# A new order of work, shared transposes and a shorter sum at the end in a delta-rule and mixture-of-experts kernel on eight cores

## The chip, the cores and the metric

The kernel runs on the 8 cores of one Trainium2 chip. Each core takes 2 of the 16 sequences and works alone; no data passes between the cores. The metric is the device time in microseconds of the slowest core. A core has a matrix engine (TensorE, PE in the rows), VectorE (DVE), ScalarE (ACT), GpSimd (POOL), and SyncE (SP), which here only issues transfers. Each engine runs its own instructions in their written order and waits for the others by semaphores.

## The reference

The input x is 16 x 512 x 128 (sequences, tokens, width). Two blocks follow each other, each on a layer norm and each added to its input:

```
x = x + attn(layernorm(x))
x = x + ffn(layernorm(x))

attn: k, q, v = short_conv(x @ W.T + b), 16 heads of 8;  beta = sigmoid(x @ Wbeta.T + bbeta)
  k, q normed per head, v = silu(v); b = beta*k, v = beta*v
  per chunk of 64 tokens, with states W_t and W_avg (8 x 8 per head):
    T  = tril(B @ K.T, -1);  U = inv(I + T) @ (V - B @ W_t)
    W_new     = W_t + K.T @ U
    W_avg_new = coef1*W_avg + coef2*W_t + K.T @ (U * w_i)
    O = (Q @ W_avg)*a + (Q @ W_t)*c + (T_mat * (Q @ K.T)) @ U
  o = rmsnorm(O) @ Wout.T + bout
ffn: 8 experts of 176, the best 2 by softmax(x @ gate.T) weighted by their scores,
  y_e = (silu(x @ G_e.T) * (x @ U_e.T)) @ D_e.T;  plus a shared expert of 352
  times sigmoid(x @ shared_gate.T)
```

## The kernel before

A core goes through its 512 tokens in 4 steps (0 to 3) of 128 tokens of both sequences; a step is held as two tiles, j = 0 and 1, of 128 rows. A step does, in this order: layer norm of the input, projections (each product as three matmuls on a high and a low half, lines 599 to 601, called a triple here), convolution, norms of k and q, products of the keys (`cross`, line 495, on GpSimd in steps 1 to 3; TensorE sums them at L650), the triangular solve (`solve`, 30 VectorE instructions, L1228 and L1230, which give X), then the recurrence.

The recurrence is 8 links in a row, four per tile. Link (j, i) makes new values `u` (`new_values`: a transpose of X into the bank ps_a, L676, and products of the state, L682), which ScalarE copies masked into Uh (L988); `w` adds them to the state bank (L691), and VectorE masks that state into Wm (L1248), which the next u reads. `S` is Q by K (L665). `O` is the output of a tile (L711, L717, L726). Its part L726 needs the tile's U spread over the partitions as UX; in steps 1 and 2 GpSimd's `usum` (UF, L1458) goes out to memory (L562) and comes back by four transfers of SP (L574, `spread`).

Then oT (L756) and xout (L765) bring the output back to the width of x; VectorE adds the input (L1293), forms layer norm (`ln2`) and x2n (`xn2`, L1139). The feed-forward stage begins with x2T, the transpose of x2n (L789); in step 3 six matmuls without use stand ahead of it (L786, `LAST_WARM`), seen as 12 rows. Then logits, 15 pairs of gate and up, and six down groups: down0 to down2 are parts 0 to 2 of tile 0, down3 to down5 those of tile 1. Parts 0 and 1 are eight experts, four each (L811, L815), part 2 the shared expert (L819). ScalarE scales each expert's 128 columns by its routing weight into `wsum` (L1041), and `combine` (L516 to L520) adds eight experts, the shared one and the input in five additions: on GpSimd for steps 0 to 2, on VectorE for step 3. SP stores a step's output (L552). Whatever stands behind down0 to down5 of a step on TensorE is the recurrence and output of the next step: the stages overlap, so the feed-forward of step 3 alone stands by itself at the end.

The order is written by hand: the table PLACES gives each item a place in one global list, and each engine takes its own items in that list (`steps`). Matmuls on constants (`keep_warm`, L825) fill 52 places in steps 0 and 1.

Of the kernel before, what the change touches and what calls it, by code (L numbers as in the profile page):

```python
# [160 lines left out]
def per(items, who):  # L161
# [7 lines left out]
    ln1=(3, 22, 153, 263),  # L169
    xn1=(5, 26, 159, 288),  # L170
    split=(6, 16, 19, 167, 168, 318),
    mix=(28, 29, 179, 327),
    prep=(7, 9, 10, 11, 15, 23, 25, 30, 60, 61, 62, 63, 64, 78, 81, 89, 100, 115, 133, 141, 157, 160, 180, 181, 186,
    192, 199, 213, 214, 223, 237, 239, 252, 256, 270, 282, 286, 296, 303, 333, 343, 352, 370, 402, 419, 423, 427,
    441, 465, 483, 496, 508),
    warm=(0, 4, 8, 17, 18, 20, 27, 36, 37, 38, 39, 53, 66, 67, 79, 80, 83, 84, 92, 94, 97, 99, 102, 111, 112, 113,
    114, 118, 120, 121, 123, 124, 125, 126, 138, 140, 151, 154, 164, 193, 194, 196, 208, 209, 210, 211, 219, 255,
    264, 274, 275, 278),
    carry=(1, 65, 130, 312),
    conv=(12, 13, 90, 105, 218, 224, 379, 386),  # L180
    values=(51, 52, 315, 353),
    cross=(31, 32, 33, 34, 35, 41, 42, 43, 44, 45, 46, 47, 48, 49, 50, 54, 55, 56, 57, 58, 70, 71, 75, 76, 86, 91,
    93, 95, 96, 116, 183, 187, 189, 190, 221, 222, 227, 229, 261, 267, 269, 273, 276, 277, 279, 347, 349, 364, 366,
    367, 371, 373, 376, 377, 380, 382, 393, 400, 417, 418),
# [8 lines left out]
    silu=(40, 117, 295, 432),  # L193
    blocks=(98, 145, 161, 259, 306, 426, 461, 495),
    stage=(142, 143, 155, 313, 356, 357, 523, 575),
    usum=(139, 144, 249, 326, 374, 490, 491, 598),
    u=(149, 152, 158, 163, 188, 200, 217, 238, 242, 250, 258, 265, 283, 297, 320, 335, 415, 425, 431, 438, 448, 460,
    469, 480, 536, 542, 545, 550, 560, 568, 579, 592),
    w=(150, 156, 162, 169, 191, 212, 226, 240, 246, 254, 260, 272, 289, 307, 324, 395, 421, 428, 435, 443, 455, 464,
    474, 494, 539, 543, 548, 554, 564, 573, 582),  # L200
    S=(148, 236, 290, 317, 437, 485, 549, 588),
    Z=(205, 234, 244, 253, 284, 299, 358, 436, 449, 463, 493, 547, 556, 583, 600),
    rep=(182, 241, 300, 359, 398, 451, 555, 601),
    spread=(202, 245, 311, 375, 429, 492, 572, 599),
    O=(215, 247, 298, 372, 462, 506, 581, 603),
    osquare=(248, 378, 507, 604),
    osum=(251, 383, 510, 605),
    onorm=(257, 388, 515, 606),
    oT=(262, 403, 533, 610),
    xout=(266, 412, 535, 612),  # L210
    ln2=(268, 413, 537, 613),
    xn2=(271, 414, 538, 615),
    store=(622, 628, 645, 649),
    ffn=(280, 285, 287, 292, 293, 294, 301, 302, 308, 309, 314, 319, 321, 322, 323, 328, 329, 331, 332, 334, 337,
# [1344 lines left out]
```

## Time and profile before

| what | value |
|---|---|
| time, median of 3 runs | 241.39 us (240.73 to 242.84) |
| profiled execution | 243.71 us |
| span of its slowest core, core 6 | 241.9 us |
| spans of the other seven cores | 235.5 to 238.1 us |
| TensorE busy | 209.8 us, 87% |
| VectorE busy | 162.4 us, 67% |
| ScalarE busy | 144.4 us, 60% |
| GpSimd busy | 77.8 us, 32% |

The span runs from the first to the last instruction of a core; the time of an execution is the slowest core's span and some 1.8 us around it. Busy times are of core 6. Waits are read as idle time of an engine before an instruction, with the engine and tile that released it. The clock is TensorE's granted clock as a share of full speed. A row of the timeline joins instructions of one line that follow each other (x12: twelve of them) and gives the time from the first's start to the last's end.

### The profile page before, as it was taken

What the parts mean: (1) busy time and instruction counts of PE and PEld (TensorE: products, weight loads), DVE (VectorE), ACT (ScalarE), POOL (GpSimd) and SP (SyncE); (2) the same over time, 40 slices, a digit from 0 to 9 for tenths busy, and PEclk for the clock granted to TensorE, in tenths of its full rate; (3) what the DMA queues carried; (4) which work ended last, traced back from release to release, by engine and by line L of the source; (5) the groups of instructions that cost most, each with busy time, mean ns of one, the idle gap of its engine ahead of it and who ended that gap; (6) DMA issues with size and microseconds to landing.
All of it is one profiled execution on the core that took longest, in us unless ns stands there. A gap on an engine that the chain in (4) does not pass through costs nothing.

```text
span 241.9 us, 6601 instructions; the slowest of 8 cores (235.5 to 241.9 us)
## 1 busy us (share of the span) xinstructions
PE 209.8 (87%) x2468; PEld 165.7 (69%) x2468; DVE 162.4 (67%) x470; ACT 144.4 (60%) x370; POOL 77.8 (32%) x130
## 2 busy tenths in 40 slices
PE   1856988887889999999999999897999999789891
PEld 0645556643566558898876878695688989589891
DVE  3377799848998668899985569977346631626333
ACT  3374458947447848867799564594454446374342
POOL 5124000194005995220009996000078105500000
PEclk9998999999999999999999999999599999979998
DMA  5994000000000002002000110200000000000000
GB/s 115 296 334 174 0 4 0 0 3 1 3 0 4 3 11 51 0 14 46 0 1 3 33 28 11 68 3 1 0 3 22 5 4 0 0 24 1 0 3 22
DMA packets 6863, 7.80 MB, mean 32 GB/s; under 512 B 2608, under 2 KB 6064, under 8 KB 6576
## 3 DMA queue, kind: packets, MB, share of 16 engines
q1 hardware_dynamic: 6832, 7.38, 10.8%
q8 instruction: 20, 0.33, 0.6%
q14 instruction: 11, 0.09, 0.1%
HBM read 6.07 MB, written 1.31 MB: 30 GB/s over the span
## 4 chain that ended last, share of the span: by engine, by line
PE 46%; ACT 16%; DVE 14%; DMA 10%; issue 8%; SPq 3%; POOL 2%; ACTq 0%; DVEq 0%; POOLq 0%
DMA xin<-in_x 6%; PE ps_f L599 4%; PE ps_prep L650 3%; PE ps_a L682 3%; PE ps_f L825 3%; ACT L866 3%; PE ps_f L600 3%; PE ps_f L601 3%; DMA UX<-u_rows 3%; PE ps_f L815 3%; DVE X L1230 3%; DVE tmp L1228 3%; PE ps_f L811 2%; ACT KTb L978 2%; PE ps_b L665 2%
## 5 line engine op out<-in xcount | busy, mean ns | idle before, releaser
L825 PE MATMUL ps_f<-c_all 128*128 128x256 f32 x104 | 31.1, 436 | 5.4 <-DMA c_all<-in_consts 5.4
L599 PE MATMUL ps_f<-x2T_high,w_low 128*128 128x256 f32 (+1 forms) x106 | 34.2, 323 | 1.1 <-issue 1.0
L1047 ACT ACTIVATE silu<-ps_f 128x256 f32<-128x256 f32 x51 | 19.3, 383 | 18.7 <-PE ps_f L601 16.4
L1351 DVE TENSOR_TENSOR hid<-silu,ps_f 128x256 f32<-128x256 f32 x51 | 21.0, 418 | 13.5 <-ACT silu L1047 11.0
L600 PE MATMUL ps_f<-x2T_low,w_high 128*128 128x256 f32 (+1 forms) x106 | 30.1, 284 | 0.0
L601 PE MATMUL ps_f<-x2T_high,w_high 128*128 128x256 f32 (+1 forms) x106 | 29.9, 282 | 0.0
L1228 DVE TENSOR_TENSOR tmp<-G,X 128x480 f32<-128x480 f32 (+14 forms) x60 | 27.0, 450 | 2.8 <-ACT G L922 1.2
L825 PEld LDWEIGHTS ps_f<-c_all 128*128 128x128 f32 x104 | 21.0, 217 | 9.0 <-DMA c_all<-in_consts 5.4
L866 ACT ACT_TABLE_LOAD x19 | 24.4, 1283 | 4.6 <-DVE want L1093 3.4
L1230 DVE TENSOR_TENSOR X<-X,tmp 128x480 f32<-128x480 f32 (+14 forms) x60 | 26.0, 433 | 1.3
L1041 ACT ACTIVATE wsum<-ps_f,mixw 128x128 f32<-128x128 f32 x63 | 18.1, 371 | 12.1 <-PE ps_f L815 11.3
L599 PEld LDWEIGHTS ps_f<-x2T_high,w_low 128*128 128x128 f32 (+1 forms) x106 | 19.7, 186 | 4.9 <-issue 2.8
L1458 POOL TENSOR_TENSOR UF<-Uh 128x128 f32<-128x128 f32 x8 | 3.8, 479 | 53.1 <-ACT Uh L988 53.1
L600 PEld LDWEIGHTS ps_f<-x2T_low,w_high 128*128 128x128 f32 (+1 forms) x106 | 19.8, 187 | 0.2 <-issue 0.2
L601 PEld LDWEIGHTS ps_f<-x2T_high,w_high 128*128 128x128 f32 (+1 forms) x106 | 19.8, 187 | 0.2
L1177 DVE SCALAR_TENSOR_TENSOR cv<-pre,w_all,cv 128x256 f32<-128x256 f32 x36 | 17.2, 483 | 3.2 <-ACT pre L904 2.4
L495 POOL TENSOR_TENSOR G<-X,K 128x240 f32<-128x240 f32 (+14 forms) x45 | 18.5, 446 | 0.3
L988 ACT ACTIVATE Uh<-ps_a,c_all 64x128 f32<-64x128 f32 x32 | 11.6, 361 | 10.8 <-PE ps_a L682 10.4
L472 POOL TENSOR_SCALAR beta<-beta 128x256 f32<-128x256 f32 x3 | 1.3, 425 | 46.7 <-DVE K L1208 46.7
L815 PE MATMUL ps_f<-w_all,hid 64*128 64x128 f32 x112 | 16.2, 284 | 0.0
L811 PE MATMUL ps_f<-w_all,hid 128*128 128x128 f32 x112 | 15.3, 279 | 0.0
L1248 DVE TENSOR_TENSOR Wm<-ps_w,c_all 128x256 f32<-128x256 f32 x31 | 13.0, 419 | 3.2 <-PE ps_w L691 3.0
(204 smaller groups left out, 472.0 us busy)
## 6 DMA issues: line engine op xcount, KB each, us to landing
whole<-in_split SPq DMA_DIRECT2D x1, 1925.0 KB, 11.8
w_all<-in_weights SPq DMA_DIRECT2D x1, 1216.0 KB, 16.9
UX<-u_rows SPq DMA_DIRECT2D x16, 64.0 KB, 2.3
c_all<-in_consts SPq DMA_DIRECT2D x1, 516.0 KB, 13.1
u_rows<-KTb SPq DMA_DIRECT2D x2, 256.0 KB, 14.9
out_y<-x SPq DMA_DIRECT2D x4, 128.0 KB, 1.7
xin<-in_x SPq DMA_DIRECT2D x1, 384.0 KB, 14.1
whole<-in_split SPq DMA_DIRECT2D x1, 256.0 KB, 3.5
```

Source lines behind the costliest of these rows:

```text
L495: eng.tensor_tensor(G[:, u, OFF[s]:OFF[s] + NCH * m].rearrange("p (c t) -> p c t", c=NCH), Bc[:, :, s + 1:], over(Kc[:, :, s], 2, m), ALU. ...
L599: pe.matmul(o, lhs[1], rhs[0], start=True, stop=False)
L600: pe.matmul(o, lhs[0], rhs[1], start=False, stop=False)
L601: return pe.matmul(o, lhs[0], rhs[0], start=False, stop=True)
L811: pe.matmul(bank[:, e * D:(e + 1) * D], hid[:, PAIRS * part + e, cols], wdown[:, PAIRS * part + e, :], start=e == 0, stop=False, skip_grou ...
L815: mm = pe.matmul(bank[:, e * D:(e + 1) * D], hid[r, E + e, cols], wdown[r, E + PAIRS * part + e, :], start=False, stop=e == PAIRS - 1, ski ...
L825: pe.matmul(ps_f[0][:, 0:2 * P], ident, c_all[:, 0:2 * P], start=True, stop=True)
L866: act.preload_act_table_set(loaded[-1])
L1047: act.activation(silu[:, k % 2, :], bank[:, 0:FREE], ACT.Silu).then_inc(ffn_act, 1)
L1228: solve_chain.step(dve.tensor_tensor(tmp[:, :, :, 0:m], over(Ts, 1, 2), over(Xu[:, :, :, s], 3, m), ALU.mult))
L1230: ins = dve.tensor_tensor(Xu[:, :, :, s + 1:], Xu[:, :, :, s + 1:], tmp[:, :, :, 0:m], ALU.add)
L1351: dve.tensor_tensor(hid[:, k, :], silu[:, k % 2, :], bank[:, 0:FREE], ALU.mult).then_inc(ffn_dve, 1)
```

## The change

Five things change.

1. The wait. In step 2, GpSimd's sum of the last tile (j = 1) waits for x2n of step 3.
2. The last sum. For tile 1 of step 3 ScalarE copies only part 0 (`by_vector`). VectorE (`finish`) adds its four experts and the input in three additions of 256, 128 and 128 columns, then adds the four experts of part 1 and the shared expert of part 2 straight out of their banks with one multiply-add of 128 columns each.
3. The last store goes as two transfers of 64 KB, one per tile; the first waits for tile 0 alone.
4. Values turned once per pair. At link 0 of a tile X is transposed twice, into both halves of ps_a; the links i = 1, 2, 3 have no transpose and add their products to the half i % 2, and Uh is copied from that half.
5. PLACES has new numbers for every kind.

```diff
-    solve=(59, 68, 69, 72, 73, 74, 77, 82, 85, 87, 88, 101, 103, 104, 106, 107, 108, 109, 119, 127, 128, 129, 131,
...
+    solve=(57, 66, 68, 75, 77, 78, 85, 90, 92, 94, 96, 104, 105, 106, 107, 108, 109, 117, 124, 125, 126, 128, 129,
...
+        def by_vector(n, j, part):
+            return n.c == STEPS - 1 and j == NJ - 1 and part > 0
...
             def store(n, u):
-                if n.c == STEPS - 1:
-                    sp.wait_ge(y_last, done(NJ - 1))
-                else:
+                if n.c < STEPS - 1:
                     sp.wait_ge(y_ready, done(n.at(NJ, NJ - 1)))
-                plain(sp)
-                sp.dma_start(out[n.at(1)], x1[:, u]).then_inc(y_out[u], 16)
+                    plain(sp)
+                    sp.dma_start(out[n.at(1)], x1[:, u]).then_inc(y_out[u], 16)
+                    return
+                for j in range(NJ):
+                    sp.wait_ge(y_last, done(j))
+                    plain(sp)
+                    sp.dma_start(out[n.at(1)][:, j:j + 1], x1[:, u, j:j + 1]).then_inc(y_out[u], 16)
...
-                pe.wait_ge(u_sb, done(n.at(LINKS * NJ, c - 1)))
-                mm = pe.transpose(ps_a[:, 0:P], X[:, v, 0, j, :], ident)
+                sub = i % HALVES
+                if i == 0:
+                    pe.wait_ge(u_sb, done(n.at(LINKS * NJ, c - 1)))
+                    for k in range(HALVES):
+                        mm = pe.matmul(ps_a[:, k * P:(k + 1) * P], X[:, v, 0, j, :], ident, start=k == 0, stop=k == HALVES - 1, is_transpose=True,
+                                       skip_group_check=True)
                 if s or c:
                     pe.wait_ge(w_sb, done(n.at(LINKS * NJ, c - 1)))
...
-                        mm = pe.matmul(ps_a[r, 0:P], X[:, v, 1, j, r], Wm[:, c % WSLOTS, b, :], start=False, stop=True,
+                        mm = pe.matmul(ps_a[r, sub * P:(sub + 1) * P], X[:, v, 1, j, r], Wm[:, c % WSLOTS, b, :], start=False, stop=True,
...
-                act.activation(Uh[r, sub, :], ps_a[r, 0:P], ACT.Copy, scale=halfmask[r, sub:sub + 1]).then_inc(u_sb, 1)
+                act.activation(Uh[r, sub, :], ps_a[r, sub * P:(sub + 1) * P], ACT.Copy, scale=halfmask[r, sub:sub + 1]).then_inc(u_sb, 1)
...
                 if who != "act":
+                    return
+                if name == "down" and by_vector(n, k // 3, k % 3):
                     return
...
+            def finish(n, at, u, j):
+                q = len(FFN) - 3
+                dve.wait_ge(ffn_act, done(n.at(per(FFN, "act"), 1 + FB + 3 * j)))
+                dve.wait_ge(mix_ready, done(n.at(1)))
+                w = wsum[:, j % 2]
+                sum_chain.start(at, 4 * j)
+                sum_chain.link(dve.tensor_tensor(w[:, 0:2, :], w[:, 0:2, :], w[:, 2:4, :], ALU.add))
+                sum_chain.link(dve.tensor_tensor(w[:, 0, :], w[:, 0, :], w[:, 1, :], ALU.add))
+                sum_chain.link(dve.tensor_tensor(w[:, 0, :], w[:, 0, :], x1[:, u, j, :], ALU.add))
+                dve.wait_ge(ffn_ps, done(n.at(len(FFN), q + 1)))
+                for e in range(PAIRS, E):
+                    sum_chain.link(dve.scalar_tensor_tensor(out=w[:, 0, :], in0=ps_f[ffn_bank(n, q + 1)][:, (e - PAIRS) * D:(e - PAIRS + 1) * D],
+                                                            scalar=mixw[:, j, e:e + 1], in1=w[:, 0, :], op0=ALU.mult, op1=ALU.add))
+                dve.wait_ge(ffn_ps, done(n.at(len(FFN), q + 2)))
+                dve.scalar_tensor_tensor(out=x1[:, u, j, :], in0=ps_f[ffn_bank(n, q + 2)][:, 0:D], scalar=mixw[:, j, E:E + 1],
+                                         in1=w[:, 0, :], op0=ALU.mult, op1=ALU.add).then_inc(y_last, 1)
...
-                    if FFN[j][0] == "down" and FFN[j][1] % 3 == 2 and m.c == STEPS - 1:
+                    if j == len(FFN) - 1 and m.c == STEPS - 1:
+                        finish(m, m.back(STEPS - 1), u, NJ - 1)
+                    elif FFN[j][0] == "down" and FFN[j][1] % 3 == 2 and m.c == STEPS - 1:
                         combine(dve, sum_chain, m.back(STEPS - 1), u, FFN[j][1] // 3, m)
...
                 elif kind == "ffn" and FFN[j][0] == "down" and FFN[j][1] % 3 == 2 and m.c < STEPS - 1:
+                    if sm == STEPS - 2 and FFN[j][1] // 3 == NJ - 1:
+                        pool.wait_ge(x2n_ready, done(m.at(1, 1)))
                     combine(pool, ffn_chain, m, u, FFN[j][1] // 3)
```

The first listing is TensorE at the end of step 2's recurrence, ahead of step 2's own feed-forward (L811, L815 and L819 are down groups of the step before; after the change L826, L830 and L834; the transpose is L690, the products L697, w L706, xout L780, x2T L804). First before, from the fourth down group to x2T:

```order
L811 MATMUL ps_f1<-w_all,hid 128x128 x4
L815 MATMUL ps_f1<-w_all,hid 128x128 x4
L765 MATMUL ps_b<-w_all,oT 128x128 x2
L676 MATMUL ps_a<-c_all,X 128x128
L682 MATMUL ps_a<-Wm,X 32x128 x2
L691 MATMUL ps_w<-Uh,KTb 32x32 x8
L819 MATMUL ps_f2<-w_all,hid 128x128 x3
L789 MATMUL ps_f0<-c_all,x2n 128x128 x2
```

And after:

```order
L780 MATMUL ps_b<-w_all,oT 128x128 x2
L690 MATMUL ps_a<-c_all,X 128x128 x2
L697 MATMUL ps_a<-Wm,X 32x128 x2
L826 MATMUL ps_f1<-w_all,hid 128x128 x4
L830 MATMUL ps_f1<-w_all,hid 128x128 x4
L706 MATMUL ps_w<-Uh,KTb 32x32 x8
L834 MATMUL ps_f2<-w_all,hid 128x128 x3
L804 MATMUL ps_f0<-c_all,x2n 128x128 x2
```

The xout group and the first u of step 3 moved ahead of down4, which now stands between that u and its w.

The second listing is TensorE at the turn into the feed-forward of step 3 (L756 and after the change L771 are oT; L786 and L801 the six matmuls without use). Before:

```order
L811 MATMUL ps_f0<-w_all,hid 128x128 x4
L815 MATMUL ps_f0<-w_all,hid 128x128 x4
L756 MATMUL ps_b<-c_all,o 128x128 x2
L811 MATMUL ps_f1<-w_all,hid 128x128 x4
L815 MATMUL ps_f1<-w_all,hid 128x128 x4
L765 MATMUL ps_b<-w_all,oT 128x128 x2
L819 MATMUL ps_f2<-w_all,hid 128x128 x3
L786 MATMUL ps_f0<-c_all 128x256 x6
L789 MATMUL ps_f0<-c_all,x2n 128x128 x2
```

And after:

```order
L771 MATMUL ps_b<-c_all,o 128x128 x2
L834 MATMUL ps_f2<-w_all,hid 128x128 x3
L826 MATMUL ps_f0<-w_all,hid 128x128 x4
L830 MATMUL ps_f0<-w_all,hid 128x128 x4
L780 MATMUL ps_b<-w_all,oT 128x128 x2
L826 MATMUL ps_f1<-w_all,hid 128x128 x4
L830 MATMUL ps_f1<-w_all,hid 128x128 x4
L834 MATMUL ps_f2<-w_all,hid 128x128 x3
L801 MATMUL ps_f0<-c_all 128x256 x6
L804 MATMUL ps_f0<-c_all,x2n 128x128 x2
```

oT and xout moved ahead of one more down group each: xout now stands ahead of down4 instead of behind it.

The third listing is GpSimd in the key products of step 3 (L495, with fewer columns each time) and the sums of step 0's feed-forward (L516 to L520). Before:

```order
L495 TENSOR_TENSOR G<-X,K 128x48
L516 TENSOR_TENSOR wsum<-wsum 128x512
L517 TENSOR_TENSOR wsum<-wsum 128x256
L518 TENSOR_TENSOR wsum<-wsum 128x128
L519 TENSOR_TENSOR wsum<-wsum,x1 128x128
L520 TENSOR_TENSOR x1<-wsum 128x128
L495 TENSOR_TENSOR G<-X,K 128x32
L495 TENSOR_TENSOR G<-X,K 128x16
L516 TENSOR_TENSOR wsum<-wsum 128x512
```

And after:

```order
L495 TENSOR_TENSOR G<-X,K 128x48
L495 TENSOR_TENSOR G<-X,K 128x32
L495 TENSOR_TENSOR G<-X,K 128x16
L516 TENSOR_TENSOR wsum<-wsum 128x512
L517 TENSOR_TENSOR wsum<-wsum 128x256
L518 TENSOR_TENSOR wsum<-wsum 128x128
L519 TENSOR_TENSOR wsum<-wsum,x1 128x128
L520 TENSOR_TENSOR x1<-wsum 128x128
L516 TENSOR_TENSOR wsum<-wsum 128x512
```

The two sums moved behind the last products.

## Rows read from the trace of the kernel before

**Rows 1.** Busy time by stretch, core 6: PE, PEld, DVE, ACT, POOL, clock, DMA.

```profile
168.55:210.40 41.85, 40.41 (x563) 34.03 (x563) 19.41 (x57) 19.98 (x54) 16.27 (x26) 0.92 0.02 5
210.40:241.90 31.50, 24.17 (x173) 22.10 (x173) 12.16 (x41) 14.29 (x39) 1.25 (x3) 0.92 0.03 10
```

**Rows 2.** The same view of core 0, between the same two places.

```profile
166.09:205.48 39.39, 37.91 (x562) 32.43 (x563) 19.40 (x57) 19.98 (x54) 16.26 (x26) 1.00 0.02 5
```

**Rows 3.** Waits of PE from 85 to 215 us: total, times, longest.

```profile
PE ps_f L789 <- DVE x2n L1139: 1.4, 3, 1.0
PE ps_b L726 <- DMA UX<-u_rows: 1.4, 2, 1.1
...
PE ps_w L691 <- ACT Uh L988: 0.9, 2, 0.5
...
PE ps_a L676 <- DVE X L1230: 0.6, 1, 0.6
PE ps_a L682 <- DVE Wm L1248: 0.3, 1, 0.3
```

**Rows 4.** Timeline at the turn of step 3: start, length, engine, idle before.

```profile
206.66 2.76 PE L786 MATMUL ps_f<-c_all 128*128 128x256 f32 x12
...
208.09 2.25 DVE L1139 TENSOR_SCALAR x2n<-x,mv,rstd 128x128 f32<-128x128 f32 x2
208.19 1.27 POOL L516 TENSOR_TENSOR wsum<-wsum 128x512 f32<-128x512 f32 x1 [2.59 <-ACT wsum L1041]
...
210.40 0.44 PE L789 MATMUL ps_f<-c_all,x2n 128*128 128x128 f32 x2 [0.98 <-DVE x2n L1139]
```

**Rows 5.** Timeline of the end.

```profile
234.04 1.14 ACT L1041 ACTIVATE wsum<-ps_f,mixw 128x128 f32<-128x128 f32 x4 [1.45 <-PE ps_f L815]
...
236.22 1.14 ACT L1041 ACTIVATE wsum<-ps_f,mixw 128x128 f32<-128x128 f32 x4 [1.03 <-PE ps_f L815]
...
239.04 0.28 DVE L519 TENSOR_TENSOR wsum<-wsum,x 128x128 f32<-128x128 f32 x1
239.36 0.29 DVE L520 TENSOR_TENSOR x<-wsum 128x128 f32<-128x128 f32 x1
239.74 0.33 SPq L552 DMA_DIRECT2D out_y<-x  x1
```

**Rows 6.** Multiply-adds of line 1177: ns least, median, most.

```profile
L1177 DVE SCALAR_TENSOR_TENSOR cv<-pre,w_all,cv x36: 475/485/486, 11.1 to 125.4; 128x256 f32<-128x256 f32 x36
```

**Rows 7.** Timeline: a link behind a triple, and a w behind a triple.

```profile
143.33 0.28 PE L601 MATMUL ps_f<-x2T_high,w_high 128*128 128x256 f32 x1
...
143.45 0.27 PE L676 MATMUL ps_a<-c_all,X 128*128 128x128 f32 x1
...
143.66 0.41 PE L682 MATMUL ps_a<-Wm,X 128*32 128x128 f32 x4
...
144.70 0.28 PE L601 MATMUL ps_f<-x2T_high,w_high 128*128 128x256 f32 x1
...
144.91 0.33 PE L691 MATMUL ps_w<-Uh,KTb 128*32 128x32 f32 x16
```

**Rows 8.** Timeline: a solve alone, and one beside GpSimd.

```profile
96.94 0.65 DVE L1228 TENSOR_TENSOR tmp<-G,X 128x480 f32<-128x480 f32 x1
...
145.15 2.90 POOL L1431 TENSOR_TENSOR QX<-Q,c_all 128x512 f32<-128x512 f32 x2
...
145.43 1.49 DVE L1228 TENSOR_TENSOR tmp<-G,X 128x448 f32<-128x448 f32 x1
```

**Rows 9.** Transfers: timeline of UX in step 1; issues with KB and us to landing.

```profile
86.89 0.45 POOL L1458 TENSOR_TENSOR UF<-Uh 128x128 f32<-128x128 f32 x1
...
89.75 2.73 SPq L574 DMA_DIRECT2D UX<-u_rows  x4
...
UX<-u_rows SPq DMA_DIRECT2D x16, 64.0 KB, 2.3
...
out_y<-x SPq DMA_DIRECT2D x4, 128.0 KB, 1.7
```

More of the change, by code:

```diff
@@ L168 @@
 PLACES = dict(
[L169 to L184, printed above, removed]
@@ L185 @@
-    convv=(14, 110, 281, 416),
-    inverse=(21, 122, 243, 411),
-    solve=(59, 68, 69, 72, 73, 74, 77, 82, 85, 87, 88, 101, 103, 104, 106, 107, 108, 109, 119, 127, 128, 129, 131,
[5 rows of a table removed]
[L193 to L214, printed above, removed]
[6 rows of a table removed]
+    ln1=(2, 28, 161, 276),
+    xn1=(3, 32, 166, 291),
+    split=(4, 23, 24, 153, 154, 164),
+    mix=(34, 39, 165, 317),
+    prep=(8, 10, 11, 12, 20, 29, 31, 35, 72, 73, 74, 76, 79, 84, 86, 93, 100, 110, 121, 146, 158, 162, 169, 171,
@@ new lines @@
+    179, 192, 199, 208, 210, 217, 245, 250, 266, 269, 284, 289, 296, 306, 323, 330, 342, 362, 373, 394, 403, 419,
+    423, 438, 460, 472, 484, 501),
+    warm=(1, 6, 7, 9, 13, 14, 17, 18, 19, 21, 22, 27, 30, 33, 40, 54, 65, 80, 81, 82, 83, 87, 88, 89, 91, 97, 98,
+    99, 102, 103, 112, 113, 115, 116, 122, 127, 138, 139, 140, 141, 148, 149, 157, 160, 196, 197, 198, 207, 227,
+    229, 234, 273),
+    carry=(5, 70, 111, 319),
+    conv=(15, 16, 95, 101, 228, 232, 379, 384),
+    values=(56, 120, 277, 365),
@@ new lines @@
+    cross=(36, 37, 38, 41, 42, 43, 44, 45, 46, 47, 48, 49, 50, 51, 53, 55, 58, 59, 60, 61, 62, 64, 67, 69, 71, 114,
+    118, 119, 131, 132, 182, 188, 191, 212, 215, 216, 222, 224, 225, 226, 230, 237, 238, 261, 263, 333, 353, 354,
+    355, 358, 359, 371, 372, 374, 375, 377, 378, 386, 388, 390),
+    convv=(25, 155, 295, 417),
+    inverse=(26, 123, 251, 398),
+    solve=(57, 66, 68, 75, 77, 78, 85, 90, 92, 94, 96, 104, 105, 106, 107, 108, 109, 117, 124, 125, 126, 128, 129,
[5 rows of a table added]
+    silu=(52, 152, 298, 422),
@@ new lines @@
+    blocks=(63, 204, 206, 278, 312, 471, 490, 507),
+    stage=(143, 144, 145, 177, 254, 325, 488, 587),
+    usum=(133, 147, 213, 281, 369, 464, 506, 582),
+    u=(150, 159, 168, 174, 181, 195, 211, 249, 256, 262, 270, 275, 285, 292, 304, 316, 418, 424, 427, 436, 444, 459,
+    469, 477, 534, 539, 543, 547, 559, 567, 581, 591),
+    w=(156, 163, 170, 178, 185, 201, 235, 252, 259, 267, 272, 280, 287, 300, 311, 393, 420, 426, 431, 440, 451, 462,
+    473, 511, 536, 540, 545, 552, 563, 574, 589),
@@ new lines @@
+    S=(167, 248, 286, 327, 430, 491, 546, 595),
+    Z=(205, 246, 255, 268, 293, 299, 339, 435, 461, 478, 487, 542, 556, 583, 601),
+    rep=(209, 253, 264, 429, 452, 554, 555, 600),
+    spread=(221, 257, 315, 448, 550, 570, 576, 598),
+    O=(214, 258, 302, 368, 474, 505, 590, 605),
+    osquare=(260, 370, 508, 606),
+    osum=(265, 380, 509, 607),
+    onorm=(271, 387, 518, 614),
+    oT=(274, 395, 519, 611),
+    xout=(279, 400, 531, 615),
+    ln2=(282, 402, 532, 616),
+    xn2=(283, 409, 533, 618),
@@ L221 @@
+    store=(553, 579, 585, 588),
+    ffn=(288, 290, 294, 297, 303, 305, 307, 308, 313, 314, 321, 322, 326, 328, 329, 331, 332, 335, 336, 337, 340,
[6 rows of a table added]
     657, 658, 659),
-    route=(291, 484, 580, 635),
-    bias=(2, 24, 390, 561),
+    route=(301, 433, 608, 635),
+    bias=(0, 309, 310, 573),
 )
@@ L586, in _ @@
             steps(body)
-            for s in y_out:
-                sp.wait_ge(s, 16 * (STEPS // 2 + 1))
+            for u in range(2):
+                sp.wait_ge(y_out[u], 16 * (STEPS // 2 + 1 + u * (NJ - 1)))
         @block.tensor
```

22 rows, old and new, of tables (ffn, solve) are left out of this document.

## The prediction

> **What bounds the kernel now.** I read the cores first, then the busy time by stage, then TensorE's waits, then the end in order of time. The cuts at 168.55 and 210.40 us are the places where TensorE turns x2n over to the feed-forward stage of step 2 and of step 3. From 168.55 to 210.40 us TensorE is busy 40.41 of 41.85 us and VectorE only 19.41 us [rows 1]: TensorE sets the pace there, and another engine counts only where TensorE waits for it, or at the very end. The last 31.50 us hold 24.17 us of TensorE.
>
> The profiled core had a slow patch. The stretch that it did in 41.85 us at a granted clock of 0.92 [rows 1] core 0 did in 39.39 us at 1.00 [rows 2], with the same instructions. So 2.46 us of the profiled 243.71 us belong to that execution: without them it would be 241.25 us, and the median of the runs is 241.39 us. I make the sum against the profile and put it against the median; a saving found in the trace is not scaled.
>
> TensorE's waits between 85 and 215 us are few [rows 3]: 1.4 us for x2n in three pieces, 1.4 us for the transfers into UX in two, 0.9 us for Uh, 0.6 us for X, 0.3 us for Wm. So a new order can win about 4.6 us from these, and what instructions are saved; nothing more, as long as TensorE sets the pace.
>
> **A. The end.** Before, ScalarE copies each bank of the last tile to memory, then VectorE adds. Part 0 is copied from 234.04 us and done at 235.18; the copies of part 1 start at 236.22 us, when the bank is full; the last add starts at 239.36 us, ends at 239.65, and the store follows 0.09 us later [rows 5]. After, VectorE does three adds on part 0 beside TensorE's work (done near 236.3 us: 235.18 and three adds by at most 0.42 each, as the last two start 0.32 us apart [rows 5]), and then five multiply-adds from the banks, starting at 236.22 to 236.3. The trace has no multiply-add of 128 columns out of a bank. Nearest are one of 256 columns, 0.485 us [rows 6], and the add of 128 columns at a pitch of 0.32 us [rows 5]. Five at 0.32 end at 237.9 us and give 1.75 us; five at 0.52 (0.485 and a gap) end at 238.9 and give 0.75 us. I take 0.37, nearer to the add because the width is the same: 236.25 + 5 x 0.37 = 238.1, which gives **1.5 us** (0.75 to 1.75). The copies dropped on ScalarE gate nothing else. The last store moves 64 KB instead of 128 KB; I cost that at nothing, since 128 KB land in 1.7 us and the 64 KB transfers of UX take 2.3 us [rows 9]: the size does not show. The Trainium skill ("DMA: Bandwidth & Descriptors", section "Anatomy of one DMA — SWDGE (gpsimd) path") gives a fixed part of about 2.0 us and bytes over 436 GB/s, fitted to transfers that GpSimd issues; by it the halved store would save an estimated 0.15 us and the sum would be 5.15 us instead of 5.0 us.
>
> **B. The turn into the last feed-forward.** Before, two x2n instructions take from 208.09 to 210.34 us beside GpSimd's sum, which starts at 208.19; TensorE has spent six warming matmuls (2.76 us) and still waits 0.98 us [rows 4]. After, xout stands ahead of the last pair of expert tiles instead of behind them (the second order listing), so x2n can start about 2.2 us earlier (a group of expert tiles: 236.22 less 234.04 [rows 5]) against the same six matmuls. GpSimd cannot be in its way, as its last sum waits for the bank that TensorE fills behind xout. The wait of 0.98 us goes: **1.0 us**. GpSimd's new wait for x2n costs nothing: behind it stand the five adds and the store of step 2, which nobody in step 3 reads, and x2n is there before the last bank is copied. If the cover is gone (x2n late), the price is that same 0.98 us.
>
> **C. Fewer transposes.** Per tile of a step one pair of transposes replaces four single ones, so 32 become 16. A link that loses its transpose: the last matmul of a triple starts at 143.33 us, the transpose 0.12 later, the values 0.21 after that; where no transpose stands, the next group starts 0.21 us after the triple (144.70 to 144.91) [rows 7]. So 0.12 us is saved per link, or 0.21 if the hop between them also goes. Of 24 links that lose theirs, 15 stand after the first turn into the feed-forward stage, where TensorE is the bound; the others lie ahead of it among waits and warming matmuls that soak the time up. The doubled ones (four there) cost 0.11 each. 15 x 0.12 - 4 x 0.11 = 1.4, and a few of them sit before a wait: **1.2 us** (0.8; 15 x 0.21 - 0.44 = 2.7).
>
> **D. The order in the middle.** From rows 3: the wait for X (0.6) goes, as the solves of step 3 start earlier on VectorE; that for Wm (0.3) goes, as that pair is no longer pinched between sums; of the 0.9 for Uh half goes, as expert tiles stand between u and w (first listing); of the two waits for UX the small one (0.27) goes, the large one (1.1) stays near 0.9, as output tile 1 of step 2 is moved ahead of the expert tiles, not behind; of x2n's 1.4 the 0.4 beside B goes. That is 2.2 us to win. Against it: one place where w and the next u of a tile now touch, which costs a wait like those for Uh and Wm, 0.3 to 0.5 us [rows 3] (+0.4), and GpSimd's products and sums, which now run in one block beside VectorE's solves (third listing). A solve of 448 columns takes 1.49 us beside GpSimd's QX (2.90 for two) and one of 480 columns 0.65 us undisturbed [rows 8]. VectorE has slack, so most is absorbed; I put 0.8 us to it. **1.0 us** (-0.5 to 3).
>
> **E. The start.** The first state links of step 1 now stand ahead of the first turn, in the place of warming matmuls, but output 0 of step 1 stands right behind the first gate and waits for UX: GpSimd's sum at 86.89 us, four transfers issued from 89.75 to 92.48, and about two more until they land [rows 9], some 94.2 us (92.48 and the 1.7 us of a store, the nearest price). TensorE gets there sooner now, as nothing but the turn and one gate stands ahead, so it is the transfers that set this place; and they start earlier by what the links ahead of that sum save, three transposes of 0.12 us. **0.3 us** (-0.5 to 1).
>
> Sum: 1.5 + 1.0 + 1.2 + 1.0 + 0.3 = **5.0 us**. 241.25 - 5.0 = 236.25, the median the same way 236.4; I say **236.3 us**. All low bounds together (0.75, 0.9, 0.8, -0.5, -0.5) give 1.45 us, all high ones 9.5 us.
>
> **Rivals.**
> *R1, the other side: the solves of step 3 become the bound.* On GpSimd nine products and two sums now run back to back; if the solves on VectorE run beside all of that, ten of them grow by 0.84 us (1.49 - 0.65 [rows 8]), 8.4 us, of which I reckon 2.5 us fall into VectorE's idle time before X is wanted. The other 5.9 us come as a wait for X before step 3's first link, and D gives nothing: 241.25 - 4.0 + 5.9 = 243.2 us. It decides when the growth beyond the idle time passes 4.0 us. For it: rows 8 and an X that TensorE already waits for [rows 3]. Against it: products are short, and the solves' later forms are too. The Trainium skill ("GPSIMD Engine Reference", section "1. Specifications") says GpSimd shares its memory interfaces with VectorE and contends with VectorE instructions in a two-port mode or with two memory inputs; the trace agrees, with 1.49 against 0.65 us.
> *R2, only the end and half of B's wait count:* the middle is a wash, as each wait removed shows up one link later. 241.25 - 1.5 - 0.5 = 239.2 us. For it: between 168.55 and 210.40 us only 1.44 us were idle, so there is little to win.
> *R3, everything counts:* the high bounds of A, C, D (all of those waits, no solve slowed) and E, 1.75 + 1.0 + 2.7 + 3.0 + 1.0 = 9.45, 231.8 us. For it: all those waits are of the sort that an order can hide. Against: a chain of waits closes up behind a removed one.
> *R4, the change does not do what it says:* GpSimd's wait moves nothing. That is in the forecast (B), since the order alone ends that collision.
>
> **How the numbers follow.** A difference under 1% (2.4 us) cannot be told from none: faster is below 239.0 us, slower above 243.8 us. Chances: the forecast 0.49 (234 to 238.5 us), R2 0.21, R3 0.18, R1 0.12. Faster: 0.49 and 0.18, and of R2 0.06, as it stands near 239.0: 0.73. Half of R1, 0.06, lies above 243.8 us: slower; the other half and R2's 0.15 are the same, 0.21. The range leaves out R1 and some 0.08 of R3: 231.5 to 240.5 us.
>
> **What would show it.** A: five VectorE multiply-adds of about 0.37 us after the last expert matmul and the last add done about 1.9 us after the bank of part 1 is full (3.4 before). B: x2n of step 3 at its usual 0.35 us and no wait ahead of that turn. C: 16 transposes in the trace, TensorE's busy time lower by about 1.2 us beside the removed warming. D: waits for X and Wm gone, UX's in step 2 kept. E: a wait of 1 to 2 us for UX in step 1. It would be wrong if solves beside GpSimd's block take 1.2 us and more in a row and X is waited for, or if the last multiply-adds take 0.5 us.

## The result, and the profile after

The changed kernel takes 238.53 us, the median of 4 runs (238.37 to 239.17), against 241.44 us of the kernel before (240.73 to 242.84): a ratio of 0.9887, 95% interval 0.9859 to 0.9915. That is 2.9 us less, where 5.0 were forecast. In some executions all cores of a die (cores 0 to 3 or 4 to 7) run at a lower clock, whatever the kernel; comparisons leave those out, and where they leave too few, a kernel below is read by its stretches.

The gain hides two large numbers. Cut each core at the four turns, the starts of x2T (L804 now, L789 before); the stretches are us:

| kernel, core | to turn of step 0 | step 1 | step 2 | step 3 | last stretch | span |
|---|---|---|---|---|---|---|
| before, core 0 | 86.26 | 38.13 | 41.70 | 39.39 | 31.24 | 236.7 |
| before, all | 85.6 to 88.1 | 38.1 to 38.3 | 41.2 to 42.6 | 39.4 (one 41.85) | 31.2 to 31.6 | 235.5 to 241.9 |
| after, core 0 | 84.15 | 36.92 | 39.32 | 37.97 | 28.94 | 227.3 |
| after, core 7 | 93.65 | 36.76 | 39.39 | 37.99 | 28.96 | 236.8 |
| after, all | 84.2 to 93.7 | 36.7 to 38.2 | 39.3 to 40.5 | 38.0 | 28.9 to 29.0 | 227.3 to 236.8 |

Behind the first turn most cores gain some 7.3 us (150.5 to 143.1 on core 0; core 5, with 145.7, gains 4.8). Ahead of it, the eight cores lie 9.5 us apart, and the slowest sets the time: core 7's span is that of core 0 before, to 0.1 us. The view of busy time by stretch of the kernel after (stretch, its length, busy us of PE, PEld, DVE, ACT and POOL, granted clock, DMA share, GB/s) shows why; first core 0, its first and its last two stretches, against [rows 1, 2]:

```profile
0.00:84.15 84.15, 64.89 (x739) 44.21 (x739) 65.41 (x186) 53.50 (x125) 31.55 (x50) 1.00 0.23 67
...
160.39:198.36 37.97, 37.45 (x560) 32.30 (x559) 17.92 (x56) 20.35 (x55) 15.49 (x24) 1.00 0.02 5
198.36:227.30 28.94, 23.01 (x174) 20.68 (x172) 13.01 (x44) 12.84 (x34) 1.67 (x4) 1.00 0.03 10
```

and core 7, the slowest, in its first stretch and pieces of it:

```profile
0.00:93.65 93.65, 72.61 (x739) 48.88 (x739) 67.13 (x186) 53.40 (x125) 33.96 (x57) 0.89 0.20 62
...
61.50:65.28 3.78, 1.63 (x36) 1.23 (x36) 3.68 (x11) 3.63 (x12) 0.00 (x0) 0.94 0.01 4
65.28:71.50 6.22, 6.22 (x56) 4.84 (x56) 3.55 (x9) 3.10 (x8) 0.41 (x1) 0.50 0.00 0
71.50:78.30 6.80, 4.58 (x131) 3.63 (x130) 6.06 (x15) 2.70 (x5) 4.04 (x4) 0.99 0.01 2
78.30:92.30 14.00, 12.98 (x165) 7.53 (x165) 7.81 (x25) 7.21 (x20) 10.89 (x20) 0.51 0.05 8
```

Both cores issue 739 matmuls there. Core 0 runs them at 2.4 GHz throughout; core 7 falls to 1.2 GHz (0.50) twice, for nearly 7 and for nearly 14 us. The last stretch, at 0.92 before [rows 1], now keeps its clock on every core up to the last matmul. What TensorE did before each fall stands in its timeline of core 7 (start, length, idle time before and what ended it), with ScalarE's and the pair of VectorE and GpSimd behind it:

```profile
62.23 1.08 PE L756 MATMUL ps_f<-UF,c_all 128*32 128x128 f32 x32
65.28 0.58 PE L608 MATMUL ps_prep<-xT_high,w_low 128*128 128x256 f32 x1 [1.97 <-ACT pre L919]
...
78.30 0.30 PE L697 MATMUL ps_a<-Wm,X 128*32 128x128 f32 x2 [2.03 <-DVE Wm L1265]
...
61.88 1.28 ACT L983 ACTIVATE QX<-Q,c_all 128x128 f32<-128x128 f32 x4
63.07 1.20 ACT L975 COPY KX<-K 32x128 f32<-32x128 f32 x4
64.30 0.56 ACT L917 ACTIVATE cv<-ps_prep,tap_bias,w_all 128x256 f32<-128x256 f32 x1
64.76 0.47 ACT L919 ACTIVATE pre<-ps_prep,w_all 128x256 f32<-128x256 f32 x1
...
75.08 1.82 POOL L1507 TENSOR_TENSOR w_low<-whole,w_high 128x768 fp32r<-128x768 f32 x1
75.28 1.70 DVE L1212 TENSOR_SCALAR norm<-norm 128x128 f32<-128x128 f32 x1
```

The second projection of step 2's keys, queries and values (done in step 1) waits 1.97 us until ScalarE has emptied the bank, and ScalarE first copies key and query blocks that the new order put ahead of it. Before, the wait in this place was 1.0 us on all eight cores (there the projection is L599):

```profile
PE ps_prep L599 <- ACT pre L904: 1.0, 1, 1.0
```

Now all cores wait 2.0 us; on six of them (not on 0 and 5) the clock is halved behind it. The second wait, 2.03 us for Wm, is on cores 1, 3, 6 and 7 alone: there VectorE's `norm` starts 0.2 us behind GpSimd's split of the weights and takes 1.7 us. On the other four it starts 0.2 to 0.3 us ahead of that split and takes 0.4 us; core 0:

```profile
71.66 0.41 DVE L1212 TENSOR_SCALAR norm<-norm 128x128 f32<-128x128 f32 x1
71.95 3.61 POOL L1507 TENSOR_TENSOR w_low<-whole,w_high 128x768 fp32r<-128x768 f32 x2
```

The turn of step 3 and the end, core 7, for [rows 4] and [rows 5]:

```profile
204.46 0.60 DVE L1156 TENSOR_SCALAR x2n<-x,mv,rstd 128x128 f32<-128x128 f32 x2
...
205.20 2.76 PE L801 MATMUL ps_f<-c_all 128*128 128x256 f32 x12
207.79 0.38 PE L804 MATMUL ps_f<-c_all,x2n 128*128 128x128 f32 x2
...
206.07 1.26 POOL L516 TENSOR_TENSOR wsum<-wsum 128x512 f32<-128x512 f32 x1 [1.89 <-ACT wsum L1058]
...
231.65 0.42 DVE L1377 TENSOR_TENSOR wsum<-wsum 128x256 f32<-128x256 f32 x1 [0.58 <-ACT wsum L1058]
...
232.76 1.51 DVE L1382 SCALAR_TENSOR_TENSOR wsum<-ps_f,mixw,wsum 128x128 f32<-128x128 f32 x4
234.31 0.35 DVE L1385 SCALAR_TENSOR_TENSOR x<-ps_prep,mixw,wsum 128x128 f32<-128x128 f32 x1
```

x2n takes 0.60 us for the pair and is there 0.14 us before the six matmuls without use begin. The last sum ends 1.90 us (232.76 to 234.66) after the bank of part 1 is full; before it was 3.43 us (236.22 to 239.65).

### The profile page after: what moved, and what is told of

Same layout as the page of the kernel before. It is cut to its first block, busy times and chain, and to the rows that moved or that the text cites. A ratio compares the mean times of both kernels' runs of the same rounds, so it can differ in the third digit from the quotient of the medians.

```text
span 236.8 us, 6572 instructions; the slowest of 8 cores (227.3 to 236.8 us)
## 1 busy us (share of the span) xinstructions
PE 207.5 (88%) x2452; PEld 162.8 (69%) x2452; DVE 162.5 (69%) x473; ACT 143.1 (60%) x365; POOL 78.8 (33%) x130
## 4 chain that ended last, share of the span: by engine, by line
PE 56%; DVE 19%; ACT 12%; issue 7%; DMA 4%; SPq 1%; POOL 0%; DVEq 0%; ACTq 0%
PE ps_f L608 6%; DVE cv L1194 4%; PE ps_f L840 4%; PE ps_f L830 4%; PE ps_f L609 4%; PE ps_f L610 4%; PE ps_a L697 4%; PE ps_f L826 4%; PE ps_prep L659 4%; DVE tmp L1245 3%; DVE X L1247 3%; PE ps_w L706 3%; ACT L881 2%; PE ps_b L674 2%; DMA c_all<-in_consts 2%
## 5 line engine op out<-in xcount | busy, mean ns | idle before, releaser
L608 PE MATMUL ps_f<-x2T_high,w_low 128*128 128x256 f32 (+1 forms) x106 | 35.1, 331 | 1.6 <-issue 1.1
L840 PE MATMUL ps_f<-c_all 128*128 128x256 f32 x104 | 30.0, 425 | 6.5 <-DMA c_all<-in_consts 6.5
L1247 DVE TENSOR_TENSOR X<-X,tmp 128x480 f32<-128x480 f32 (+14 forms) x60 | 26.7, 445 | 1.3
L840 PEld LDWEIGHTS ps_f<-c_all 128*128 128x128 f32 x104 | 20.5, 211 | 9.6 <-DMA c_all<-in_consts 6.5
L1245 DVE TENSOR_TENSOR tmp<-G,X 128x480 f32<-128x480 f32 (+14 forms) x60 | 26.1, 436 | 1.2
L1058 ACT ACTIVATE wsum<-ps_f,mixw 128x128 f32<-128x128 f32 x59 | 16.9, 377 | 6.2 <-PE ps_f L830 5.2
L1194 DVE SCALAR_TENSOR_TENSOR cv<-pre,w_all,cv 128x256 f32<-128x256 f32 x36 | 17.7, 496 | 2.7 <-ACT pre L919 1.9
L495 POOL TENSOR_TENSOR G<-X,K 128x240 f32<-128x240 f32 (+14 forms) x45 | 17.9, 433 | 0.1
L697 PE MATMUL ps_a<-Wm,X 128*32 128x128 f32 x124 | 13.9, 306 | 3.6 <-DVE Wm L1265 3.6
L659 PE MATMUL ps_prep<-G,c_all 128*128 128x480 f32 x28 | 15.4, 632 | 1.0 <-ACT G L937 0.4
L830 PE MATMUL ps_f<-w_all,hid 64*128 64x128 f32 x112 | 16.2, 284 | 0.0
```

Source lines behind the costliest of these rows:

```text
L608: pe.matmul(o, lhs[1], rhs[0], start=True, stop=False)
L659: mm = pe.matmul(bank[:, 0:GCOLS], blockones, G[:, v, r * GCOLS:(r + 1) * GCOLS], start=True, stop=True)
L697: mm = pe.matmul(ps_a[r, sub * P:(sub + 1) * P], X[:, v, 1, j, r], Wm[:, c % WSLOTS, b, :], start=False, stop=True, skip_group_check=True)
L830: mm = pe.matmul(bank[:, e * D:(e + 1) * D], hid[r, E + e, cols], wdown[r, E + PAIRS * part + e, :], start=False, stop=e == PAIRS - 1, ski ...
L840: pe.matmul(ps_f[0][:, 0:2 * P], ident, c_all[:, 0:2 * P], start=True, stop=True)
L1194: ins = dve.scalar_tensor_tensor(out=cv[:, u, x_], in0=pre[:, u, x_, :, j:j + TOK], scalar=convw[:, x_, j:j + 1], in1=cv[:, u, x_], op0=AL ...
```

## The experiments

Theory: the stretches behind the first turn gain what the change promises, and more; the idle stretch of 2 us that the order made in step 1 costs the clock, and that gives most of it back. Rivals: the clock falls there anyway; the missing transposes make the idle time; the gains belong to other parts of the change. A ratio below compares with the kernel before as it ran beside that kernel: 242.3 us for runs 1, 4, 5 and 7, 242.7 us for runs 2, 3, 8 and 10, and 242.3 us for runs 6, 9, 11 and 12. "Kernel 1" is the changed kernel with the edit of run 1.

**1. Four warming matmuls in the wait.** Places between the repeat of U (209) and the second projection (210):

```diff
-    warm=(1, 6, 7, 9, 13,
+    warm=(209.2, 209.4, 209.6, 209.8, 1, 6, 7, 9, 13,
```

> The changed kernel with four more warming matmuls ahead of the second projection triple of step 1, where TensorE idles for 2 us (63.3 to 65.3 us on core 7). Theory: that idle stretch is what lets the granted clock fall to half on most cores from 65 us on, and the rest (a second wait of 2.0 us for Wm, half clock until 92 us) follows from it. Then no core is below 1.0 between 60 and 95 us, the first x2T stands at 84 to 86 us on every core instead of 84 to 94, and the time is 229 to 232 us. Rival: the clock falls there whatever TensorE does, or the second wait causes it by itself: the first x2T still stands at 90 us or later on some cores and the time stays at 237 to 239 us.

232.86 us, ratio 0.9618 (0.9576 to 0.9659). The first turn stands at 85.0 to 86.3 us on all cores, and the wait for `pre` is gone. By stretch, core 3:

```profile
60.00:64.00 4.00, 3.68 (x73) 2.75 (x75) 3.83 (x10) 3.47 (x12) 0.00 (x0) 1.00 0.02 4
64.00:68.00 4.00, 3.96 (x68) 2.99 (x60) 3.86 (x11) 3.19 (x10) 0.00 (x0) 1.00 0.00 0
```

Work that computes nothing made the changed kernel 5.7 us faster: 238.53 to 232.86 (2.7% by the two ratios). The Wm wait of 2.0 us is gone too (longest now 0.6), so it followed from the first fall: that answers both rivals. The time is 0.9 us above the range given, as the step 1 stretch now takes 36.8 to 38.7 us: output 0 waits for UX by up to 2.2 us.

**2. Two instead of four.**

```diff
+    warm=(209.2, 209.4, 1, 6, 7, 9, 13,
```

> The changed kernel with two warming matmuls instead of four in the 2 us wait of step 1, which leaves about 1.1 us of it idle, as much as the kernel before has there. Theory: an idle stretch of that length did not lower the clock before, so this does as well as four: 231 to 234 us. Rival, any idle stretch there does it in proportion: the first x2T at 88 to 90 us on some cores, 235 to 237 us.

233.23 us, 0.9594 (0.9544 to 0.9645), first turn at 84.4 to 87.2 us: as good as four. The wait left is 0.9 us on every core, so the idle time need only be shortened to what the kernel before has (1.0 us).

**3. Taking away what makes TensorE wait.** ScalarE's key blocks of step 1, tile 0, behind the norms:

```diff
-    blocks=(63, 204, 206, 278,
+    blocks=(63, 204, 245.5, 278,
```

> The changed kernel with one ScalarE item of step 1 (the key blocks of tile 0, four copies, 1.20 us) moved from ahead of the copies of the first projection bank to behind the norms; no warming matmul added. Theory: TensorE's 2.0 us wait for pre is there because ScalarE copies key and query blocks for 3.7 us first, so the wait shrinks to about 0.8 us, the clock stays at 1.0 on nearly all cores, the first x2T stands at 83 to 86 us and the time is 229 to 234 us. Rival: the idle time is not what matters but the missing warming work around it: the first x2T still at 88 us or later on some cores, 237 to 239 us.

237.95 us, 0.9797 (0.9753 to 0.9841). The waits of core 0 from 55 to 92 us (total, times, longest):

```profile
PE ps_b L674 <- POOL QX L1468: 4.1, 1, 4.1
...
PE ps_prep L608 <- ACT pre L919: 0.7, 1, 0.7
```

The wait for `pre` fell to 0.7 us, near the 0.8 reckoned, and no core's clock fell there: that half of the theory holds. But the item `blocks` also holds GpSimd's QX of the same tile, which moved with the copies, behind nine more key products (on core 0 it starts at 87.37 us instead of 80.69). TensorE waited 4.1 us for it ahead of the first turn, and now the clock fell at that wait on all eight cores (0.50 from 88 to 95 us on core 0); the first turn comes at 88.8 to 91.4 us. The run is neither number's case: one idle stretch was exchanged for a longer one, with the same end.

**4. The order alone**, on the kernel before (the table of places only).

> The kernel before with the new table of places alone: old single transposes, old last sum, one last store, no wait of GpSimd. Theory: the order alone makes the new idle stretch in step 1, so some cores reach the first x2T at 90 us or later; from the first to the last turn it gains about 4 us (119.4 to some 115.5), the last stretch is 30.4 us instead of 31.3 since its clock stays at 1.0; time 241 to 243 us. Rival: the missing transposes make the idle stretch; then the first x2T stands near 86 us on all cores and the time is 236 to 238 us.

238.03 us, 0.9824 (0.9777 to 0.9871). The wait of 2.0 us for `pre` is there, with the old transposes, so the order makes it; the clock falls on three cores, 0, 4 and 7, though all eight wait as long (first turn 84.6 to 88.2 us). Core 0:

```profile
64.00:66.00 2.00, 0.67 (x27) 0.40 (x16) 1.90 (x7) 1.94 (x7) 0.00 (x0) 1.00 0.00 0
66.00:68.00 2.00, 1.36 (x8) 1.02 (x10) 1.93 (x5) 1.04 (x3) 0.00 (x0) 0.70 0.00 0
68.00:70.00 2.00, 2.00 (x46) 1.81 (x43) 1.89 (x6) 1.10 (x4) 0.34 (x1) 0.50 0.00 0
```

The damage is smaller than with the whole change, since the second wait does not follow here: on these three cores `norm` starts 0.3 us ahead of GpSimd's split and takes 0.4 us. So the time is the rival's, 236 to 238 us, and its reason is not: the idle stretch comes with the order. The stretches: 36.9, 40.2, 39.05 and 30.57 us. That is 3.1 us less than 119.2 from the first to the last turn, and 0.7 less behind it.

**5. Pairs of transposes alone**, on the kernel before.

> The kernel before with values turned once per pair and nothing else changed. Theory by the forecast's term C: 1.2 us less between the first and the last turn (119.4 to 118.2), head unchanged at 86 us, time 240.2 us. Rival, the upper price of a transpose (0.21 us): 2.7 us less, 238.7 us. Rival, the links wait for ScalarE or VectorE anyway: 0 to 0.4 us less, 241 to 241.4 us.

243.16 us (238.75 to 246.94, 11 runs), 0.9949 (0.9900 to 0.9998). That is 1.2 us less than 242.3, the theory's own number, but the interval reaches from 0.05 to 2.4 us, so the third case is not excluded. The cores spread over 232.9 to 237.0 us, and the stretch of step 3 over 38.2 to 41.9 us at clocks that differ, so this run alone says little of what a transpose costs.

**6. Pairs taken back**, on kernel 1 (four matmuls, old single transposes).

> The changed kernel with four warming matmuls in the wait of step 1 and with the old transposes, one per link. Theory by the two stretches in which the order alone (40.16 and 39.05 us) and the changed kernel (39.30 and 37.97 us) differ: the transposes give 1.9 us from the second to the fourth turn and 0.1 us in the stretch of step 1, so this kernel takes 2.0 us more than with pairs, about 234.9 us. Rival by the forecast's term C: 1.2 us more. Rival: it was the sum out of the banks or GpSimd's wait that shortened those stretches: 0 us more there.

The time (241.81 us, 236.41 to 251.41) spreads too widely for a verdict. The stretches tell: step 3 takes 39.02 to 39.05 us on all cores against 37.95 to 37.99 in kernel 1; step 2 takes 40.16 on the one core without a long wait, against 39.3 in kernel 1. Pairs give 1.07 + 0.86 = 1.93 us in these two; run 4, with single transposes too, has the same 40.16 and 39.05. The other cores take 41.3 to 46.7 us for step 2. Core 2, with 46.3, waits 1.7 us for UX, and its clock falls behind that wait:

```profile
156.00:162.00 6.00, 6.00 (x27) 5.55 (x27) 3.02 (x12) 2.64 (x10) 0.00 (x0) 0.50 0.01 1
```

**7. The last sum alone**, on the kernel before (`by_vector`, `finish`, two stores).

> The kernel before with the last tile ended out of the banks by VectorE and the last output in two transfers, nothing else changed. Theory by the forecast's term A: 1.5 us less, all of it behind the last matmul (3.4 us from the full bank of part 1 to the last add becomes 1.9), time 239.9 us. Rival, the first transfer delays the second or the copies taken from ScalarE also help: 0.8 or 2.3 us less, 240.6 or 239.1 us.

240.86 us, 0.9944 (0.9913 to 0.9976). The last stretch takes 29.0 to 29.95 us, its median 29.66 against 31.36: 1.7 us less, and step 3's stretch is as before (39.35). The time moved by 1.4 us by the ratio (0.6 to 2.1).

**8. The turn alone**, on the kernel before:

```diff
-    oT=(262, 403, 533, 610),
-    xout=(266, 412, 535, 612),
-    ln2=(268, 413, 537, 613),
-    xn2=(271, 414, 538, 615),
+    oT=(262, 403, 533, 608.5),
+    xout=(266, 412, 535, 610.4),
+    ln2=(268, 413, 537, 610.6),
+    xn2=(271, 414, 538, 611.5),
```

> The kernel before with only oT, xout, layer norm and x2n of step 3 moved ahead of one more down group, as in the changed order. Theory by the forecast's term B: x2n at 0.6 us for the pair, no wait of 0.98 us ahead of the last x2T, 1.0 us less from the third to the fourth turn (39.36 to 38.4); and, beyond the forecast, the clock of the last stretch stays at 1.0 and it takes 30.5 us instead of 31.3: 239.6 us in all. Rival: the clock falls in the last stretch for another reason and it stays 31.3 us: 240.4 us. Rival, the oT and xout moved wait in their new places: 241 us or more.

241.17 us, 0.9926 (0.9888 to 0.9963), 1.8 us less than 242.7 (0.9 to 2.7). The wait of 0.98 us is gone, but step 3's stretch falls by 0.5 us only (39.39 to 38.88, on the four cores whose clock stays at 1.00 around its start): oT in its new place waits 0.4 us for the output that it turns, so the third case came in part. The last stretch is 30.53 to 30.60 us on every core instead of 31.2 to 31.6, with no fall of the clock before its last matmul. First two pieces of the kernel before (core 3), then the same place here (core 0):

```profile
207.00:209.00 2.00, 1.10 (x6) 0.83 (x7) 0.25 (x1) 1.08 (x2) 0.29 (x1) 0.71 0.19 66
209.00:211.00 2.00, 2.00 (x12) 2.00 (x10) 0.52 (x3) 1.82 (x4) 0.00 (x0) 0.50 0.04 8
```

```profile
205.70:208.60 2.90, 1.39 (x11) 0.79 (x9) 0.42 (x1) 1.30 (x3) 1.67 (x4) 1.00 0.04 15
208.60:211.00 2.40, 2.40 (x21) 2.30 (x20) 0.52 (x3) 2.36 (x5) 0.00 (x0) 1.00 0.13 44
```

In the kernel before, x2T follows a wait of 0.98 us [rows 4], and waits of 1.0 and 0.5 us stand behind it; the clock falls there on all eight cores. Runs 5 and 7 leave this turn as it was, and there it falls on four and on six cores (on one core of run 5 the first wait is only 0.3 us): the waits make the fall likely, not certain. With the first of the three gone it falls on none of eight.

**9. Without GpSimd's wait**, on kernel 1.

> The changed kernel with four warming matmuls in the wait of step 1, without GpSimd's wait for x2n ahead of its last sum. Theory by the forecast's term B: the order alone keeps sum and x2n apart, so every stretch stays as with the wait: 37.97 us from the third to the fourth turn, 28.95 us behind it, time as with four matmuls alone (232 to 233 us). Rival: the sum starts before x2n is done, x2n takes over 1 us again; then the third stretch grows only if that passes the six matmuls ahead of x2T, so by 0 to 1 us.

Its four times (232.12, 233.97, 246.33 and 248.48 us) lie too far apart for a verdict, so only the stretches count: 37.96 to 37.98 and 28.93 to 28.99 us, those of kernel 1 to 0.04 us. The sum starts at 199.48 us on core 0, x2n ends at 198.53: the wait changes nothing.

**10. Without the six matmuls ahead of the last x2T**, on kernel 1 (`LAST_WARM = 0`).

> The changed kernel with four warming matmuls in the wait of step 1 and without the six ahead of the last x2T. Theory: since x2n now stands ready 0.1 us before these six begin, they are 2.6 us of pure delay: the third turn to turn stretch falls from 37.97 to 35.4 us, the clock in the last stretch stays at 1.0, 2.3 to 2.6 us less than with four matmuls alone (about 230 us). Rival: without them the waits of 1.0 and 0.5 us behind x2T let the clock fall as in the kernel before, and the last stretch grows from 28.95 by 1 to 3 us: nothing gained or a loss.

232.06 us, 0.9550 (0.9503 to 0.9596). Step 3's stretch takes 35.37 to 35.40 us, 2.6 less; the last stretch takes 29.34 to 30.05, up to 1.1 more, as the clock falls on three cores behind waits of 1.1 and 0.5 us (core 3):

```profile
200.00:202.00 2.00, 1.46 (x8) 1.40 (x8) 0.69 (x3) 1.70 (x3) 1.77 (x5) 0.69 0.00 0
202.00:204.00 2.00, 2.00 (x12) 2.00 (x11) 0.01 (x1) 1.97 (x5) 0.42 (x1) 0.50 0.19 66
```

Both cases came in part: 1.5 to 2.2 us are left per core. The median is 0.8 us below kernel 1, and the intervals overlap.

**11. Output 0 of step 1 later**, on kernel 1.

```diff
-    O=(214, 258, 302, 368,
+    O=(214, 258, 305.5, 368,
```

> The changed kernel with four warming matmuls in the wait of step 1 and with output 0 of step 1 placed behind up0, the next u and gate1 instead of ahead of them. Theory: its wait for UX (0.5 to 2.2 us on the cores of the run with four matmuls alone) is covered by about 1.1 us of work, so the stretch of step 1 falls from 36.8 to 38.7 us to 36.7 to 37.5, and the time by 0.5 to 1 us (232 us). Rival: the transfers land later still or the wait moves to the next reader, the stretch stays as it is.

234.28 us, 0.9647 (0.9615 to 0.9679): not better. The wait for UX is gone, and step 1's stretch takes 38.4 us on every core, as two others take its place (core 0, 85 to 125 us):

```profile
PE ps_prep L659 <- POOL G L495: 1.1, 1, 1.1
PE ps_a L697 <- DVE Wm L1265: 0.7, 1, 0.7
```

**12. Together:** kernel 1, output 0 later, and the six matmuls replaced by two behind x2T and one behind the logits, in the waits themselves.

```diff
-LAST_WARM = 6
+LAST_WARM = 0
...
                 elif name == "logitsT":
+                    if n.c == STEPS - 1:
+                        for _ in range(2):
+                            pe.matmul(bank[:, 0:2 * P], ident, c_all[:, 0:2 * P], start=True, stop=True)
...
                 elif name == "logits":
+                    if n.c == STEPS - 1:
+                        pe.matmul(bank[:, 0:2 * P], ident, c_all[:, 0:2 * P], start=True, stop=True)
```

> The changed kernel with three edits more: four warming matmuls in the wait of step 1, output 0 of step 1 behind up0, the next u and gate1, and the six matmuls ahead of the last x2T replaced by two behind it (while TensorE waits 1.0 us for its halves) and one behind the logits (0.5 us). Theory: the third stretch takes 35.4 us as without the six, the last stretch 28.95 us since the clock has no reason to fall, the step 1 stretch as with the late output: 229.5 to 231 us. Rival: matmuls without use in those waits delay x2T's copies or do not keep the clock: last stretch 29.3 to 30 us, 231 to 232 us.

231.48 us (231.21 to 236.54), 0.9539 (0.9509 to 0.9569), 4.6% below the kernel before: the lowest median of all, though its interval overlaps that of run 10. Step 3's stretch is 35.4 us and the last one 29.10 to 29.16 us on all eight cores, with no fall of the clock before its last matmul, so three matmuls in the waits do what six ahead of them did. With the late output its step 1 stretch is still 38.4 us; the same kernel with the output where the change put it was not tried.

## Why the prediction was right or wrong

It became faster, by 1.1% (0.85 to 1.4), and the time lies in the range, but that is luck: two errors of the sum cancel. Terms A to D, 4.7 us, were too small by some 2.6 us in all (7.3 us behind the first turn of core 0), and a loss that no term held took most of it back. The time lies nearest to R2's 239.2 us, and R2's reason did not come true either: the middle was no wash, it gained more than forecast.

**A (1.5 us)** held: five multiply-adds at 0.38 us each (0.37 taken), 1.53 us less by the profile. The trace now shows the 128-column multiply-add at 0.35 us, near the add of the same width as chosen. The halved store, costed at nothing, is worth a little: from the last add to the span's end 2.1 us pass now on every core (2.09 on core 7) against 2.2 to 2.4 before (2.25 on core 6). The 1.53 and these 0.16 us make the 1.7 us of run 7. The Trainium skill's page "DMA: Bandwidth & Descriptors", section "Anatomy of one DMA — SWDGE (gpsimd) path", gives bytes over 436 GB/s as the part of a transfer that grows with its size, fitted to transfers that GpSimd issues; by it the halved store, which SP issues here, would save an estimated 0.15 us, and the 0.16 us of this trace agree in size.

**B (1.0 us)** had the mechanism right and the size from the wrong place: the wait goes, for 0.5 us net (run 8), since oT gets a wait of its own; another 0.75 us come from the last stretch, whose clock no longer falls. The prediction had a clock of 0.92 in both stretches of core 6 before it [rows 1], called the first a slow patch of that core and asked nothing of the second; in the last stretch the clock fell on every core of that execution. That GpSimd's wait does nothing held (run 9).

**C (1.2 us)** was mis-sized: 1.93 us in steps 2 and 3 (run 6), and 0.1 us in step 1 (36.9 with single transposes, 36.8 with pairs), 2.0 us in all. In steps 2 and 3 twelve links lose a transpose and three carry a second one, so with the forecast's 0.11 us for a second one a lost transpose gave (1.93 + 3 x 0.11) / 12 = 0.19 us. There the upper price, 0.21 us, was the one to take, which fits a hop between transpose and products that goes with the transpose [rows 7]; in step 1 the three links that lose theirs gave (0.1 + 0.11) / 3 = 0.07 us each, and no run says why.

**D (1.0 us)** was too small: the order takes 3.1 us between the turns (run 4), less B's 0.5, 2.6 us, near the upper bound of 3. The charge of 0.8 us for solves beside GpSimd did not come, and the waits for UX in step 2 that the forecast kept, 0.43 and 0.37 us on core 0 before, are gone there (core 7 still has one of 0.36). R1's collision exists, but it did not grow: the first four solves of step 3 take 0.92, 0.80, 0.86 and 0.62 us on core 0, where the kernel before took 1.03, 0.65, 1.44 and 1.03; a later one takes 1.52, and X is not waited for.

**E (0.3 us, -0.5 to 1)** is the step that failed. It looked at the matmuls and at UX, and took what was moved on ScalarE ahead of the first turn as free. The block copies, moved ahead of a projection's copy, made TensorE's wait 2.0 us long instead of 1.0, and what that costs is not 1.0 us more: on the slowest core the clock halves for some 20 us in all, the first turn comes at 93.65 us instead of the 84.15 us of core 0, whose clock stayed up. Against the 86.3 us of before this is a gain of 2.1 us on core 0 and a loss of 7.4 us on core 7. No rival held it: R1 looked for the other side in step 3. The wait for UX that the term was built on is 0.5 to 0.8 us on three cores and absent on five, not 1 to 2 us. Run 1 shows the cause; runs 3 and 4 show that it is the order of ScalarE's items.

On the slowest core gain and loss thus cancel (236.8 us against 236.7 of an ordinary core before). That 2.9 us are left in the time is because the kernel before has a slow core too: its median time lies some 3 us above what its ordinary cores would give (241.4 less 1.8 is 239.6; 236.7).

The prediction took that slow core out of its base as a matter of one execution (2.46 us), and there it went wrong too. On core 6 the clock stands at 0.51 from 168.5 to 175.5 us, behind waits of 0.60, 0.46 and 0.18 us for X, Uh and x2n within some 3 us; core 0 waits as long there and keeps its clock. Around this turn of step 2 the clock fell on 7 of the 32 cores in the four profiles with the old order (before, runs 5, 7 and 8), and on none of the 80 in the ten with the new one, which has no wait for X. With eight cores and the slowest counting, such a patch is part of the kernel's time; that the new order removes it is likely, but no run tests this alone.
